# Parts of the keys placed into gram through DRAM instead of by copies within SBUF

## What was changed

Each part is stored once from SBUF to a DRAM tensor of its own, in the layout of gram's rows, and loaded from there. The orders of the parts are changed to `hhmmhl` and `lmmhhh`: the same six products of parts in other places. Equal parts in neighbouring places are loaded by one transfer that reads the part two or three times. That makes three stores and seven loads per step for twelve copies. All four stores of the keys to `keys_dram` are issued after the loads of gram. The load of `keys_v` moves out of `spread` to behind the issue of `o_t` (in step 0 it stays behind `spread`). In the first step, VectorE splits m and l right after h, and the mask's rows are written after the parts are placed. VectorE overwrites a part when its store to DRAM is done, where it waited for the copies into gram.

```diff
-LEFT_PARTS = "hhhmml"
-RIGHT_PARTS = "lmhhmh"
+LEFT_PARTS = "hhmmhl"
+RIGHT_PARTS = "lmmhhh"
+def runs(order):
+    at, found = 0, []
+    for c, same in groupby(order):
+        n = len(list(same))
+        found.append((c, at, at + n))
+        at += n
+    return found
+RUNS = tuple(runs(order) for order in (LEFT_PARTS, RIGHT_PARTS))
...
-    PLACED = len(LEFT_PARTS) + len(RIGHT_PARTS)
+    PLACED = sum(len(found) for found in RUNS)
+    part_dram = {c: nc.dram_tensor(f"part_{c}_dram", (2, D, H * NB * ROW), BF16, kind="Internal").ap() for c in "hml"}
...
             def spread(a):
...
-                start = a.i == 0
-                if not start:
-                    store_keys(0)
-                    store_keys(1)
+                def store_part(c, done):
+                    sp.wait_ge(done, split)
+                    wait(sp, ld_gram[a.par], 16 * PLACED * a.uses)
+                    sp.dma_start(part_dram[c][a.par].rearrange("d (a x) -> (d a) x", a=H // KC),
+                                 part[c][:, :, :, :].rearrange("p k t m -> p (k t m)")).then_inc(st_part[c], 16)
+
+                def load_part(c):
+                    sp.wait_ge(st_part[c], 16 * split)
+                    for side, found in enumerate(RUNS):
+                        for o, first, end in found:
+                            if o == c:
+                                src = part_dram[c][a.par].unsqueeze(0).to_broadcast([end - first, D, H * NB * ROW])
+                                sp.dma_start(gram[D * first:D * end, a.par, side].rearrange("p h t m -> p (h t m)"), src)\
+                                    .then_inc(ld_gram[a.par], 16)
+
+                store_part("h", h_done)
+                store_part("m", m_done)
                 wait(sp, g_mm, read)
                 if a.i == 1:
                     sp.wait_ge(su_u, UCH)
                     mask_rows(1)
-                for c, done in (("h", h_done), ("m", m_done), ("l", l_done)):
-                    sp.wait_ge(done, split)
-                    for side, order in enumerate((LEFT_PARTS, RIGHT_PARTS)):
-                        for g, o in enumerate(order):
-                            if o == c:
-                                sp.dma_start(gram[g:PARTS * D:PARTS, a.par, side], part[c][:, :, :, :])\
-                                    .then_inc(ld_gram[a.par], 16)
-                    if c == "m" and not start:
-                        store_keys(2)
-                        store_keys(3)
-                if start:
-                    for q in range(4):
-                        store_keys(q)
+                load_part("h")
+                store_part("l", l_done)
+                load_part("m")
+                load_part("l")
+                if a.i == 0:
+                    mask_rows(0)
+                for q in range(4):
+                    store_keys(q)
+                if a.i == 0:
 
                     sp.wait_ge(su_rows_ev, 3)
                     sp.dma_start(rows_dram, row_sb[0:B, :]).then_inc(st_rows, 16)
+            def load_values(a):
+                read, stored = CH * (a.i - 1), 64 * (a.uses + 1)
                 sp.wait_ge(st_keys[a.par], stored)
                 wait(sp, av_mm, read)
                 sp.dma_start(keys_v[:, a.par, :, :], ...)
...
                 if "B" in stages:
                     ... # the four issues of o_t
+                if "P" in stages:
+                    load_values(following(s))
+                if "B" in stages:
                     load_gates(s)
...
-            mask_rows(0)
             sp.wait_ge(part_pads, 3)
             spread(Step(0, 0, 0))
+            load_values(Step(0, 0, 0))
             decoder_out()
...
             def split_high(a):
 
                 dve.wait_ge(keys_ev, 4 * (a.i + 1))
-                if not (a.i == 0):
-                    before = preceding(a)
-                    dve.wait_ge(ld_gram[before.par], 16 * PLACED * (before.uses + 1))
+                wait(dve, st_part["h"], 16 * a.i)
                 dve.tensor_copy(tokens_of("h"), by_batch(keys)).then_inc(h_done, 1)
...
             first = Step(0, 0, 0)
             split_high(first)
+            split_middle(first)
+            split_low(first)
             dve.wait_ge(ld_w, 16 * 4)
...
-            split_middle(first)
-            split_low(first)
             prepare_a(following(first))
```

More of the change, by code:

```diff
@@ L19 @@
 from contextlib import ExitStack
+from itertools import groupby
 import concourse.bass as bass
@@ L76, in cond_resid_kernel @@
     GAIN = 1.0 / float(S) ** 0.5
-    PARTS = len(LEFT_PARTS)
-    PLACED = len(LEFT_PARTS) + len(RIGHT_PARTS)
+    PLACED = sum(len(found) for found in RUNS)
     NDEC = w_dec.shape[1]
@@ L189, in cond_resid_kernel @@
         ld_keys = [sem(f"ld_keys{p}") for p in range(2)]
+        st_part = {c: sem(f"st_part_{c}") for c in "hml"}
         ld_gram = [sem(f"ld_gram{p}") for p in range(2)]
@@ L349, in spread @@
             def spread(a):
-                evacuated, read, split, stored = 4 * (a.i + 1), CH * (a.i - 1), a.i + 1, 64 * (a.uses + 1)
+                evacuated, read, split = 4 * (a.i + 1), CH * (a.i - 1), a.i + 1
                 sp.wait_ge(keys_ev, evacuated)
@@ L742, in split_middle @@
                 dve.wait_ge(r1_done, a.i + 1)
+                wait(dve, st_part["m"], 16 * a.i)
                 dve.tensor_copy(tokens_of("m"), by_batch(rest)).then_inc(m_done, 1)
@@ L747, in split_low @@
                 dve.wait_ge(m_done, a.i + 1)
+                wait(dve, st_part["l"], 16 * a.i)
                 dve.tensor_tensor(tokens_of("l"), by_batch(rest), tokens_of("m"), ALU.subtract)\
```

## The computation

```python
kx = modulated_linear(x, s, k_aff_w, k_aff_b, k_w, k_b).reshape(B, N, H, D)   # H = D = 16
q = k = v = kx
scores = einsum('bnhd,bnjd->bnhj', q, k) / sqrt(D)      # 16 x 16 for each token
A = softmax(scores, axis=-1)
x = x + modulated_linear(einsum('bnhj,bnjd->bnhd', A, v).reshape(B, N, F), s, o_...)
x = x + clip(modulated layer)                           # 256 x 256 weights of the batch
x = x + relu(x @ w_down) @ w_up + x                     # rank 64
x = x + x @ (U V) + bias                                # rank 30, U decoded from cond
```

## Baseline

| | before |
|---|---|
| time, median of 3 runs | 332.96 us (332.01 to 334.62) |
| time of the profiled execution | 333.33 us |
| its span | 331.6 us |
| PE busy | 254.0 us (77%) |
| DVE, ACT, POOL busy | 212.1, 160.3, 134.7 us |
| 16 DMA engines, share of the span by the first queue's packets | 71.6% |
| DMA share from 144 to 237 us, in windows of 31 us | 0.85, 0.82, 0.90 |
| moved by DMA | 57.60 MB, in 62120 packets |
| HBM read, written | 17.79 MB, 8.92 MB |
| chain that ended last: PE, SP's queue, DMA | 30%, 26%, 17% |

### Its profile

How to read it: one execution, slowest core, us unless ns; L and a number is a source line. 1 busy time by engine, 2 the same in 40 slices (tenths; PEclk the granted TensorE clock), 3 DMA queues, 4 the chain that set the end, 5 groups by cost and what they waited for, 6 DMA issues and landing times.

```text
span 331.6 us, 9369 instructions
## 1 busy us (share of the span) xinstructions
PE 254.0 (77%) x3981; PEld 195.4 (59%) x3981; DVE 212.1 (64%) x356; ACT 160.3 (48%) x278; POOL 134.7 (41%) x136
## 2 busy tenths in 40 slices
PE   3859963529489869869987998699699686864873
PEld 2716752417268658648856885587488475743642
DVE  0216466944259978957996899589869973861220
ACT  2413327522335856555764758294838443571021
POOL 8420405421761534722751575155527522540210
PEclk9766785755899999997998999799979996979889
DMA  6996986997898267978796879779888956005201
GB/s 168 399 225 157 223 199 149 208 223 139 172 204 236 71 128 196 222 215 199 192 227 177 202 185 242 171 206 234 209 198 194 242 135 142 20 1 83 93 0 63
DMA packets 62120, 57.60 MB, mean 174 GB/s; under 512 B 26768, under 2 KB 47296, under 8 KB 61950
## 3 DMA queue, kind: packets, MB, share of 16 engines
q1 hardware_dynamic: 61822, 56.78, 71.6%
q0 software_dynamic: 256, 0.22, 0.2%
HBM read 17.79 MB, written 8.92 MB: 81 GB/s over the span
## 4 chain that ended last, share of the span: by engine, by line
PE 30%; SPq 26%; DMA 17%; issue 10%; DVE 7%; POOL 5%; ACT 3%; ACTq 0%; POOLq 0%; DVEq 0%
SPq L372 14%; DMA gram<-part_l 12%; PE psum L1064 8%; SPq L299 6%; PE psum L996 6%; PE psum L1018 5%; DMA o_t<-o_rows 3%; DMA up_row<-rows_dram 3%; SPq L405 2%; PE psum L1074 2%; PE psum L1034 2%; SPq L355 2%; ACT diag L610 2%; PE psum L1115 2%; DVE z L760 1%
## 5 line engine op out<-in xcount | busy, mean ns | idle before, releaser
L610 ACT ACTIVATE diag<-z_t 32x512 f32<-32x512 f32 x128 | 80.2, 626 | 23.0 <-DVE z_t L777 20.4
L482 POOL TENSOR_TENSOR z<-z,row_inv 128x512 f32<-128x512 f32 x32 | 35.3, 1104 | 102.5 <-DVE row_inv L770 102.5
L599 ACT ACTIVATE z<-z 128x512 f32<-128x512 f32 x32 | 20.2, 632 | 81.1 <-DVE z L760 81.0
L1018 PE MATMUL psum<-gram 98*32 98x32 bf16 x2048 | 38.3, 245 | 20.3 <-DMA gram<-part_l 12.2
L1034 PE MATMUL psum<-diag,keys_v 128*16 128x128 f32 x1024 | 37.5, 297 | 20.0 <-ACT diag L610 20.0
L1018 PEld LDWEIGHTS psum<-gram 98*32 98x32 bf16 x2048 | 35.1, 158 | 26.8 <-issue 12.4
L1034 PEld LDWEIGHTS psum<-diag,keys_v 128*16 128x16 f32 x1024 | 28.5, 113 | 28.7 <-ACT diag L610 20.0
L1064 PE MATMUL psum<-o_t,w_mod 128*128 128x256 f32 x128 | 33.2, 418 | 10.0 <-DMA o_t<-o_rows 8.8
L996 PE MATMUL psum<-x_t,w_mod 128*128 128x256 f32 x128 | 39.6, 477 | 0.4 <-DVE w_mod L896 0.4
L789 DVE COPY o_rows<-psum 128x512 f32<-128x512 f32 x32 | 33.4, 1043 | 5.3 <-PE psum L1034 4.9
L1064 PEld LDWEIGHTS psum<-o_t,w_mod 128*128 128x128 f32 x128 | 26.7, 212 | 15.8 <-DMA o_t<-o_rows 9.7
(11 more groups left out here) (115 smaller groups left out, 335.6 us busy)
## 6 DMA issues: line engine op xcount, KB each, us to landing
gram<-part_h SPq DMA_DIRECT2D x48, 264.0 KB, 5.6
gram<-part_m SPq DMA_DIRECT2D x32, 264.0 KB, 7.5
gram<-part_l SPq DMA_DIRECT2D x16, 264.0 KB, 6.7
x_in<-in_x_dram SPq DMA_DIRECT2D x8, 512.0 KB, 10.6
keys_dram<-keys SPq DMA_DIRECT2D x32, 128.0 KB, 6.7
keys_v<-keys_dram SPq DMA_DIRECT2D x8, 512.0 KB, 3.5
o_t<-o_rows SPq DMA_DIRECT2D x32, 128.0 KB, 4.3
out_dram<-out_sb SPq DMA_DIRECT2D x8, 512.0 KB, 9.1
```

The source lines that it names most:

```text
L482: pool.tensor_tensor(z[:, b], z[:, b], row_inv[:, b, :].unsqueeze(2).to_broadcast([P, GC, 32]), ALU.mult).then_inc(norm_done, 1)
L610: act.activation(diag[r, b, :, r], z_t[r, b], ACT.Copy).then_inc(diag_done, 1)
L1018: last = mm(psum[32 * q:32 * q + 32, SC + n % 2, 32 * g:32 * g + 32], left[:, :, q * G + grp], right[:, :, q * G + grp], start=True, stop= ...
```

## Expected

It took a steady step to be bound by TensorE's order of work plus transfers of gram and o_t. From 333 us it subtracted 6 (six steps), 5 (start) and 1 (step 0's split), giving 321 us, range 311 to 331.

## On the chip

Change in run time: +89.7%.

The time went from 333.79 us (median of four runs, 332.01 to 336.69) to 633.5 us (632.89 to 635.56): 1.897 times as long, 95% interval 1.882 to 1.912. The first fence has lines of the page after: the span, the busy times with shares of the span, the 40 slices (tenths of PE's busy time, of the granted TensorE clock and of the DMA engines' time; GB/s moved), and the chain that ended last.

The account below looks back on a forecast made before the run.

Parts of the forecast that it names:

- The loads run at the 240 KB per us of the 3855 KB load at the start: Gram's loads, steady step: 3.2 MB with l's store between take about 14 us from 161, landing near 176 to 177.
- The store of l between the loads: Steady step: the store of part l was counted inside the loads' about 14 us.
- The first store needs two microseconds: Steady step, before gram's loads: two microseconds for the first store, so the loads start from an estimated 161.
- o_t becomes the next wait once gram is early: Output projection, steady step: o_t lands about 186 and becomes the next wait; 1 us gained in each of six steps.
- Moving the keys_v load gives 5 us back at the start, and splitting step 0 earlier 1 us: Start: 5 of POOL's 13.41 us wait before um_pad come back; step 0's earlier split gives perhaps 1 us.
- The way to the other side: DRAM round trip and queued stores delay gram or o_t by 1 us a step, about 339 us; slower given 0.12.

## Afterwards

### Why the prediction was wrong

**The main cause of the 300 us: the loads of equal parts from DRAM into gram ran on two or three of sixteen DMA engines, and where loads ran on more, their rows met in few partitions.** A load of n equal copies had the copies, 2 or 3, as the slowest dimension of its source, and two or three 16.9 KB rows were in flight for 331 us of the run. With one load per copy, and nothing else changed, sixteen were in flight and the time fell from 633.5 to 456.9 us. With the 16 rows of each load spread over gram's 96 partitions instead of 16 neighbours it fell to 361.7 us. Without the DRAM trip the rest took 342.4 us, against 333.7 before. So in this order 177 us are the engines, 95 the neighbouring partitions, 19 the round trip, 9 the rest. The kernel before with neighbouring partitions and nothing else changed went to 424.3 us, which shows the second cause apart from the first. The split of the last 28 us is the least certain: with the copies kept the loss is 2 to 5% by its interval.

The Trainium skill, "DMA: Bandwidth & Descriptors", sections "Why a DMA increments its semaphore by 16 and not by 1" and "Rules for kernel authors", says that the number of engines is the largest up to 16 that divides the slowest dimension of both sides, that they are the lowest-numbered ones, and that "a leading zero-stride broadcast of c copies" confines the transfer to at most c engines. The trace agrees, with three and then two rows in flight at 0.635 us each, and with a store behind them of which thirteen sixteenths went at once, one sixteenth after 10 us and two after 20; with the broadcast inside (slowest dimension 16) the same rows went sixteen at a time and the kernel took 370.5 us. The Trainium skill, "SBUF — State Buffer", section "Door 1: The DMA port swizzle", says that DMA bandwidth depends on how many of 16 ports the partitions reach. By the map of the Trainium skill 16 neighbours reach 4 ports and 32 neighbours 8; every sixth of 96 partitions reaches 13 or 14, an estimate from that map. With sixteen rows of 16.9 KB in flight the medians were 2.189, 1.179 and 1.079 us, or 123, 229 and 251 GB/s. The first two rates stand to each other nearly as their ports (1.86 for 2), the third gains less than its ports.

Step by step:

- *The loads run at the 240 KB per us of the 3855 KB load at the start and land near 176 to 177, three microseconds earlier than gram did.* This step failed. That rate belongs to a load of 128 rows of 30.8 KB into 128 partitions; the loads of the change had a leading dimension of 2 or 3 copies and ran two or three rows at a time. A stretch of one step in which PE stood still (198 to 222 us) moved 84 GB/s, and gram came 51.5 us after the first load, where 20 us had passed from the first copy. Row length was taken for what made that load fast. It does not settle the rate: with sixteen rows of the same length in flight a row took 2.189 us into neighbouring partitions and 1.079 us into spread ones.
- *The store of l between the loads costs little.* Failed by the same cause: issued behind the loads of h, it landed after 23.66 us, because its shares on the two busiest engines had to wait for their 33 rows. Even with one load per copy and the rows spread over the partitions it took 6.43 us in one step.
- *The first store needs two microseconds.* Mis-sized. With one load per copy and spread rows (361.7 us) the store of h landed 9.62 us after its issue in one step, and 8.0 in the median; the output's store and the load of `x_in`, issued before it, landed 2.1 and 0.7 us ahead of it. In the kernel before the first copies were issued without such a step. That this is the larger part of the 19 us is read from that chain and was not tried alone.
- *o_t becomes the next wait once gram is early, and 1 us per step is won.* The mechanism was seen, the gain was not. With the twelve copies within SBUF kept and the rest of the change (342.4 us), PE's wait for gram fell from 12.2 to 3.5 us, while those for `o_t` and `x_in` rose from 9.7 to 25.8 us: the kernel lost 9 us. That `x_in`, the input of a later step, stands in the same queue was not in the sum.
- *Moving the keys_v load gives 5 us back at the start, and splitting step 0 earlier 1 us.* With the copies kept and the rest of the change, POOL reached `um_pad`, where it takes up the decoder's values, at 78.73 us in place of 81.67, 3 us of the 5, and the first scores began at 44.3 us in place of 44.9; the whole kernel was slower all the same. In the measured change `um_pad` was reached at 154.25 us, and the first scores began at 81.2.
- *The way to the other side: 339 us, from queueing and the round trip.* The direction was right and the size was not; a gram 1 us late per step was thought of, where in one step of the measured change gram came 31 us later behind its first transfer than before.

### What to carry to other kernels

Before a transfer's time is taken from another one's rate, compare the slowest dimension of both sides and the partitions it writes: here a broadcast of 2 or 3 in front of a 16-row block saved five loads per step and left thirteen of sixteen DMA engines idle for most of a wait. A DMA share of 2 or 3 tenths beside a long wait for DMA is the sign; rows in flight settle it. And a trip through DRAM in a full queue waits for one landing after the other: with every load on sixteen rows at a time and its rows spread, the longer pieces did not pay for a chain of three, 361.7 us against 342.4 with the copies kept.

### What the runs showed of the hardware

- One DMA engine moved a 16.9 KB row from DRAM in 0.635 us (26.6 GB/s) when two or three ran; with sixteen in flight the same row took 1.079 us into partitions six apart, 1.179 us within blocks of 32, 2.189 us into 16 neighbours.
- Loads with a broadcast in front, issued together, share the same two or three engines and do not fill the others: 33 rows of part h on each of two engines set a 24 us wait, while thirteen engines had one row each (worked out from the rows in flight and from when the pieces of the store behind them ran).
- A small transfer over all engines waits for the slowest of them: a 264 KB store landed after 23.66 us behind the three loads of part h, 104 of its 128 pieces having started within 2.7 us. The four stores of keys behind the loads of parts m and l took 21.25 us of SyncE's time only to be issued.
